# Two full attentions: scores made twice, by rows and with keys on partitions, sums from a ones column in v, near biases as three bfloat16 parts added by TensorE

## The diff under test

Both attentions get a new phase. Heads are worked on in quads. For each head and query tile a "unit" makes the scores by rows, and VectorE only takes the lowest of each row (with bias or mask); the values themselves are discarded. The lows, split in two bfloat16 parts, are turned and put into eight further contraction rows of qT (K_ROWS is 72), with a selecting -1 in kT. Then a "column" makes the scores of 128 keys by 512 queries with the low already subtracted; ScalarE takes the exponential straight from PSUM into pT; TensorE multiplies it with v, which has a column of ones, so the sum comes as a ninth row. Four heads share a PSUM bank in column groups of 32. The output is copied, turned back, and divided. In layer 0 the bias is constant (and made zero) on the one side, constant on the other side (the bias operand of the exponential, "far"), and in the 256 columns between it is split by GpSimd in three bfloat16 parts that TensorE adds with an identity matmul. In layer 1 the diagonal block gets its mask by such a matmul. Units of the next quad are spread between the columns of the present one; the units of the first quad run ahead of all columns. The output phase has one output matrix of 128 rows in place of four stacked ones. The diff, cut to its core:

```diff
@@ -289,21 +289,18 @@
             eng.wait_ge(full_ready[n], BANKS)
-            source = full[n][:].rearrange("p (t n) -> p t n", n=P)
-            if n == 0 and buckets is not None:
-                source = source[:, :, ::-1]
-            by_tile = [x[:].rearrange("p (t n) -> p t n", n=P) for x in (part[n][0], rest[n])]
-            eng.tensor_copy(by_tile[0], source).then_inc(parts_ready[n], 1)
+            source = full[n][:, ::-1] if n == 0 and buckets is not None else full[n][:]
+            eng.tensor_copy(part[n][0][:], source).then_inc(parts_ready[n], 1)
             eng.wait_ge(parts_ready[n], 1)
-            eng.tensor_tensor(by_tile[1], source, by_tile[0], ALU.subtract)
+            eng.tensor_tensor(rest[n][:], source, part[n][0][:], ALU.subtract)
             eng.drain()
             eng.tensor_copy(part[n][1][:], rest[n][:]).then_inc(parts_ready[n], 1)
...
-                sp.wait_ge(vec_ready, 4)
-                sp.dma_start(vec_dram, vec[:]).then_inc(stored, 16)
+                sp.wait_ge(above_ready, 1)
+                sp.dma_start(vec_dram, above[:]).then_inc(stored, 16)
...
+            if buckets is not None:
+                dve.wait_ge(vec_ready, 4)
+                dve.tensor_scalar(above[:], vec[:], vec[:, 2 * L - 1:2 * L], None, ALU.subtract).then_inc(above_ready, 1)
...
+Q4 = 4
+FAR = 6 * P
+NP_NEAR = 3
+NEAR = 2 * P
+AUG, K_ROWS = 64, 72
+def column_attention_phase(nc, S, name, heads, causal, operands, v_sb, O, w_out, bias_rows=None):
...
+    D = E // heads
+    QUADS, HALVES = heads // Q4, L // BANK
+    PER = BANK // P
+    steps = [(hf, kt) for hf in range(HALVES) for kt in range(PER * (hf + 1) if causal else NT)]
+    units = [(hf, qt, hh) for hf in range(HALVES) for qt in range(PER * hf, PER * hf + PER) for hh in range(Q4)]
+    NS, NU = len(steps), len(units)
+    OPS, BIASES, PT = 3, 2, 3
+    def first_col(i):
+        hf, kt = steps[i]
+        return max(0, P * kt - BANK * hf) if causal else 0
+    def far_cols(i):
+        hf, kt = steps[i]
+        return min(BANK, max(0, FAR - P * kt - BANK * hf))
+    def near_cols(i):
+        hf, kt = steps[i]
+        return (far_cols(i), min(BANK, max(0, FAR + NEAR - P * kt - BANK * hf))) if bias_rows is not None else (0, 0)
...
+                    if g >= OPS:
+                        sp.wait_ge(columns, column_use(step_of(g - OPS + 1, 0) - 1, hh) + 1)
+                    for dst, dram in ((qT[b], operands[0]), (kT[b], operands[1])):
+                        for j in range(NP3):
+                            sp.dma_start(dst[j * D:(j + 1) * D, :], dram[j, h * D:(h + 1) * D, :]).then_inc(qk_ready[b], 16)
+                    sp.dma_start(qT[b][NP3 * D:K_ROWS, :], zero[NP3 * D:K_ROWS, :]).then_inc(qk_ready[b], 16)
+                    if bias_rows is not None:
+                        if g >= BIASES:
+                            sp.wait_ge(lows, (g - BIASES + 1) * NU)
+                            sp.wait_ge(far_ready, Q4 * (g - BIASES) + hh + 1)
+                        row = bias_rows[h, :]
+                        sp.dma_start(bias[bias_slot(g, hh)][:], bass.AP(row.tensor, row.offset, [[1, P], [1, BIAS_COLS]])).then_inc(bias_ready[bias_slot(g, hh)], 16)
+                        if g >= OPS:
+                            sp.wait_ge(parted, 3 * (Q4 * (g - OPS) + hh + 1))
+                        sp.dma_start(near[b][:], bass.AP(row.tensor, row.offset + FAR, [[1, P], [1, NEAR]])).then_inc(near_ready[b], 16)
+            w, w_dram = w_out
+            sp.dma_start(w, w_dram).then_inc(w_loaded, 16)
+            sp.wait_ge(w_loaded, 16)
...
+                        pool.wait_ge(bias_ready[bias_slot(g, hh)], 16 * (g // BIASES + 1))
+                        pool.tensor_scalar(far[:, h:h + 1], bias[bias_slot(g, hh)][:, 0:1], -1.0, None, ALU.mult).then_inc(far_ready, 1)
+                    pool.drain()
+                    for hh in range(Q4):
+                        b = op_slot(g, hh)
+                        x, to = near[b][:], near_parts[b]
...
+                        pool.wait_ge(near_ready[b], 16 * (g // OPS + 1))
+                        if g >= OPS:
+                            pool.wait_ge(columns, column_use(step_of(g - OPS + 1, 0) - 1, hh) + 1)
+                        pool.tensor_copy(to[:, 0, :], x).then_inc(parted, 1)
+                        pool.drain()
+                        pool.tensor_tensor(near_rest[:], x, to[:, 0, :], ALU.subtract)
+                        pool.drain()
+                        pool.tensor_copy(to[:, 1, :], near_rest[:]).then_inc(parted, 1)
+                        pool.drain()
+                        pool.tensor_tensor(to[:, 2, :], near_rest[:], to[:, 1, :], ALU.subtract).then_inc(parted, 1)
+                        pool.drain()
+                for hf in range(HALVES):
+                    pool.wait_ge(row_copied, HALVES * g + hf + 1)
+                    cols = slice(hf * BANK, (hf + 1) * BANK)
+                    for hh in range(1, Q4):
+                        pool.tensor_copy(qT[op_slot(g, hh)][AUG:K_ROWS, cols], qT[op_slot(g, 0)][AUG:K_ROWS, cols]).then_inc(rows_done, 1)
...
+            def unit(g, k):
+                hf, qt, hh = units[k]
+                b, use = op_slot(g, hh), g * NU + k
+                if k < Q4:
+                    pe.wait_ge(qk_ready[b], 16 * N_DMA * (g // OPS + 1))
+                    if g == 0 and hh == 0:
+                        pe.wait_ge(k_zeroed, 16 * OPS * Q4)
+                    if g == 0:
+                        pe.wait_ge(sel_ready, hh + 2)
+                    elif g < OPS:
+                        pe.wait_ge(k_ready, Q4 * (g - 1) + hh + 1)
+                if use >= 2:
+                    pe.wait_ge(lows, use - 1)
+                for j in range(0, unit_keys(k), BANK):
+                    m = min(BANK, unit_keys(k) - j)
+                    mm = pe.matmul(ps[:, 2 * (use % 2) + j // BANK, 0:m], qT[b][0:K_ROWS, qt * P:(qt + 1) * P], kT[b][0:K_ROWS, j:j + m], start=True, stop=True)
+                mm.then_inc(scored, 1)
+            def column(g, i, hh):
+                hf, kt = steps[i]
+                n, b, a = step_of(g, i), op_slot(g, hh), first_col(i)
+                use = column_use(n, hh)
+                if kt == 0:
+                    pe.wait_ge(row_copied, HALVES * g + hf + 1)
+                    if hh:
+                        pe.wait_ge(rows_done, (Q4 - 1) * (HALVES * g + hf) + hh)
+                if use >= 2:
+                    pe.wait_ge(p_ready, use - 1)
+                out, diagonal = ps[:, 4 + use % 2, :], causal and kt // PER == hf
+                nb, ne = near_cols(i)
+                mm = pe.matmul(out[:, a:BANK], kT[b][0:K_ROWS, kt * P:(kt + 1) * P], qT[b][0:K_ROWS, hf * BANK + a:(hf + 1) * BANK], start=True,
+                               stop=not diagonal and ne == nb)
+                if ne > nb:
+                    at = nb + BANK * hf - (FAR - P * kt)
+                    pe.wait_ge(parted, NP_NEAR * (Q4 * g + hh + 1))
+                    for part in range(NP_NEAR):
+                        mm = pe.matmul(out[:, nb:ne], ident_b[:], near_parts[b][:, part, at:at + ne - nb], start=False, stop=part == NP_NEAR - 1)
+                if diagonal:
+                    mm = pe.matmul(out[:, a:a + P], ident_b[:], after_b[:], start=False, stop=True)
+                mm.then_inc(columns, 1)
+            def product(n):
+                g, i = divmod(n, NS)
+                hf, kt = steps[i]
+                a = first_col(i)
+                if n == 0:
+                    pe.wait_ge(v_ready, 1)
+                if kt == 0 and (g or hf):
+                    pe.wait_ge(u_ready, HALVES * g + hf)
+                for hh in range(Q4):
+                    pe.wait_ge(p_ready, column_use(n, hh) + 1)
+                    mm = pe.matmul(ps[hh * 32:hh * 32 + D + 1, 6, a:BANK], v[:, kt, Q4 * g + hh, :], pT[n % PT][:, hh, a:BANK],
...
+            def turn_rows(g, hf):
+                pe.wait_ge(rows_ready, HALVES * g + hf + 1)
+                misc_free("rows", g, hf)
+                for j in range(PER):
+                    mm = pe.matmul(ps[AUG:K_ROWS, 7, j * P:(j + 1) * P], rows[:, g % 2, PER * hf + j, :, :].rearrange("p h s -> p (h s)"), S.ident[:], start=True, stop=True)
+                mm.then_inc(rows_turned, 1)
+            def turn_out(g, hf):
+                pe.wait_ge(u_ready, HALVES * g + hf + 1)
+                misc_free("out", g, hf)
+                    mm = pe.transpose(ps[:, 7, j * P:(j + 1) * P], U[:, hf, j * P:(j + 1) * P], S.ident[:])
+                mm.then_inc(u_turned, 1)
+            for k in range(NU):
+                unit(0, k)
+            for g, hf in rows_before:
+                turn_rows(g, hf)
+            for n in range(QUADS * NS + 2):
+                g, i = divmod(n, NS)
+                if g < QUADS:
+                    begin, end = (unit_end[i - 1] if i else 0), unit_end[i]
+                    ks = list(range(begin, end)) if g + 1 < QUADS else []
+                    for hh in range(Q4):
```

(136 more changed lines are left out.)

131 lines of the change are left out of this document (added).

## The computation

```python
# layer 0, attention: not causal, a bias by relative position
q, k, v = proj(wq, bq), proj(wk, bk), proj(wv, bv)          # 16 heads, head_dim 8
scores = einsum('bhqd,bhkd->bhqk', q, k) / sqrt(8)
n = i_query - j_key           # bucket: 0 for n <= 0, n itself below 16, logarithmic above, at most 31
attn = softmax(scores + rel_bias[bucket(n)])
out = einsum('bhqk,bhkd->bhqd', attn, v) @ wo.T + bo
# layer 1, attention: causal, no bias
scores = where(tril, einsum('bhqd,bhkd->bhqk', q, k) / sqrt(8), -inf)
out = einsum('bhqk,bhkd->bhqd', softmax(scores), v) @ Wo
```

## Where the time went without the edit

| | value |
|---|---|
| time, median of 3 runs | 3291.7 us (3269.86 to 3421.09) |
| span of the profiled execution | 3237.9 us (a time of that same execution is not shown; the fastest timed one took 3269.86 us) |
| busy share of the span: PE, DVE, ACT, POOL | 81%, 66%, 60%, 26% |
| layer 0 attention, first scores to last products | 48.0 to 344 us |
| its output phase | 345.7 to about 369 us |
| layer 1 attention, first scores to last products | 779.9 to 985 us |
| its output phase | 986.5 to about 1005 us |
| spans of the eight cores | 3222.7 to 3237.9 us |
| granted TensorE clock, median of die 0 and of die 1 | 0.892, 0.890 |

### Profiler output for the unedited kernel

The page is one execution under the profiler, slowest core; times in us unless marked ns, Lnnn a source line. Parts: engine busy times, 40 slices in busy tenths (PEclk is TensorE's granted clock), DMA queues, the critical chain, the costliest instruction groups (busy, mean ns, idle before and its releaser), DMA issues. The chain is left out here.

```text
span 3237.9 us, 53443 instructions; the slowest of 8 cores (3222.7 to 3237.9 us)
## 1 busy us (share of the span) xinstructions
PE 2608.9 (81%) x17024; PEld 1827.9 (56%) x17024; DVE 2130.9 (66%) x6060; ACT 1951.3 (60%) x4650; POOL 828.3 (26%) x797
## 2 busy tenths in 40 slices
PE   6999587874995234699999999979448989989896
PEld 3555366662554122366666666656336777777775
DVE  4999477665993999267777777622335666666664
ACT  4999376753881232267777777623216777777773
POOL 1000245421000488100000000000035555555550
PEclk7999799996996666589999999989658999999997
DMA  3222100001000122211011101010020000000000
GB/s 99 68 67 63 64 1 1 1 1 52 17 20 18 39 78 78 54 28 28 16 28 28 29 14 35 1 53 1 17 78 2 27 28 13 23 15 27 8 1 4
DMA packets 77087, 99.27 MB, mean 31 GB/s; under 512 B 11181, under 2 KB 60890, under 8 KB 75610
## 3 DMA queue, kind: packets, MB, share of 16 engines
q1 hardware_dynamic: 76554, 95.33, 10.2%
q0 software_dynamic: 256, 0.52, 0.1%
HBM read 70.73 MB, written 25.10 MB: 30 GB/s over the span
## 5 line engine op out<-in xcount | busy, mean ns | idle before, releaser
L578 PE MATMUL l2a_att_ps<-l2a_att_kT,l2a_att_qT 68*128 68x512 f32 (+3 forms) x1536 | 579.3, 517 | 18.2 <-DMA l2a_att_kT<-l2a_k_node 18.2
L578 PEld LDWEIGHTS l2a_att_ps<-l2a_att_kT,l2a_att_qT 68*128 68x128 f32 x1536 | 275.1, 199 | 232.5 <-issue 202.0
L652 ACT ACTIVATE l2a_att_other<-l2a_att_ps 128x512 f32<-128x512 f32 (+3 forms) x384 | 184.7, 490 | 243.6 <-PE l2a_att_ps L578 243.6
L713 DVE TENSOR_TENSOR l2a_att_s<-l2a_att_ps,l2a_att_other 128x512 f32<-128x512 f32 (+3 forms) x384 | 208.5, 555 | 155.4 <-ACT l2a_att_other L652 151.9
L718 DVE CUSTOM_DVE_ANT_0 l2a_att_s<-l2a_att_s,mask 128x128 f32<-128x128 f32 (+7 forms) x256 | 194.2, 759 | 34.8 <-issue 1.4
L1285 DVE CUSTOM_DVE_ANT_0 l3f_layers_s<-l3f_layers_ps,l3f_layers_mask 128x160 f32<-128x160 f32 x384 | 108.8, 321 | 145.8 <-PE l3f_layers_ps L1127 139.5
L641 ACT ACTIVATE l2a_att_s<-l2a_att_s,l2a_att_least 128x128 f32<-128x128 f32 (+7 forms) x256 | 197.8, 773 | 0.0
L548 POOL COPY l2a_att_weight<-l2a_weight 128x16 f32<-128x16 f32 x16 | 10.6, 665 | 691.6 <-PE l2a_att_ps L609 691.5
L1247 ACT ACTIVATE l3f_layers_s<-l3f_layers_s,l3f_layers_low 128x160 f32<-128x160 f32 x384 | 160.3, 418 | 16.0 <-DVE l3f_layers_low L1285 14.5
L1076 PE MATMUL l3f_layers_ps<-l3f_layers_wqkv,l3f_layers_hT 128*128 128x512 f32 x288 | 157.2, 687 | 14.8 <-DMA l3f_layers_wqkv<-in_L_ffn_Wqkv 14.1
L1148 PE MATMUL l3f_layers_ps<-l3f_layers_v,l3f_layers_pT 128*128 128x64 f32 x768 | 142.5, 268 | 31.6 <-ACT l3f_layers_pT L1261 30.3
(11 more groups left out here) (531 smaller groups left out, 6819.2 us busy)
## 6 DMA issues: line engine op xcount, KB each, us to landing
l0a_att_bias<-l0a_vec SPq DMA_DIRECT2D x16, 960.0 KB
l3f_layers_wqkv<-in_L_ffn_Wqkv SPq DMA_DIRECT2D x6, 1536.0 KB, 6.6
l2a_q<-l2a_route_q_stage SPq DMA_DIRECT2D x8, 1024.0 KB, 5.3
l2a_k<-l2a_route_k_stage SPq DMA_DIRECT2D x8, 1024.0 KB, 5.3
l2a_att_qT<-l2a_q SPq DMA_DIRECT2D x16, 512.0 KB
l2a_att_kT<-l2a_k SPq DMA_DIRECT2D x16, 512.0 KB
l2f_w<-in_L_ffn_W SPq DMA_DIRECT2D x2, 2048.0 KB
l3f_layers_wo<-in_L_ffn_Wo SPq DMA_DIRECT2D x6, 512.0 KB, 4.3
```

The costliest lines, as they stand in the source:

```text
L578: mm = pe.matmul(banks[:, c, 0:w], qT[b][0:K, at:at + P], kT[b][0:K, c * L + k0:c * L + k0 + w], start=True, stop=True)
L652: act.activation(other[:, use % 2, 0:w], unit_banks(use)[:, 1, 0:w], ACT.Copy).then_inc(other_ready, 1)
L713: dve.tensor_tensor(x[:, k0:k0 + w], banks[:, 0, 0:w], other[:, use % 2, 0:w], ALU.min).then_inc(unit_read, 1)
```

## Expected

Both attentions were taken as bound by PE, DVE and ACT at once. Savings of 46 us (layer 0), 55 us (layer 1) and about 10 us (output phases), with the projection gaining a few microseconds, gave about -108 us: 3184 us, range 3130 to 3245.

## Timing with the edit

New time over old: 1.0103, so slower.

The kernel after took 3279.79 us (median of 20 runs, 3269.83 to 3339.12), the kernel before 3275.32 us in the same comparison (20 runs, 3237.32 to 3480.35). The ratio is 1.0103, with a 95% interval of 1.0078 to 1.0128: slower by about 1%, 33 us.

A forecast was written before the change was run, and what follows sets the result against it.

The forecast's parts named there:

- its parts, 46, 55 and 10 us: Savings forecast for layer 0's attention (46 us), layer 1's attention (55 us) and both output phases together (about 10 us).
- That VectorE and ScalarE are relieved: Layer 0: VectorE keeps 155 us of lows, loses scaling and evacuation; ScalarE loses 149 us, keeps 154 us of exponentials.
- The step of layer 0's loop: Layer 0's column loop: TensorE near 2.9 us a step, 64 steps of about 3.0 us, 192 us.
- The step of layer 1's loop: Layer 1's column loop: 48 steps of about 2.5 us, 120 us.
- The front: First quad's rows run alone: 42 us in layer 0, with biases some 8 us later, and 27 us in layer 1.
- The output phases: Output phases of both layers: each loses 48 of 64 matmuls, saving about 10 us together.
- The way to the other side: Both loops: columns wait in turn, steps take 4.3 and 3.8 us, kernel 3330 us; slower by over 2% had 0.04.

## Afterwards

### Why the prediction was wrong

Forecast were 3184 us, faster by 108 us (its parts, 46, 55 and 10 us, come to 111); measured is a kernel slower by 1% (ratio 1.0103, interval 1.0078 to 1.0128). The main cause: the change took both attentions from three engines that worked side by side to a loop in which TensorE's work and its waits for ScalarE stand one behind the other, and put a stretch in front in which almost nothing runs. On core 1, counted from the end of the projection, layer 0's loop of 64 steps takes 252 us and its front 89 us, 341 us together, where the old pipeline with its loads took 310 us; in layer 1 it is 161 and 81 us against 228 us. Against the forecast the two loops are 52 and 41 us longer and the two fronts 25 and 31 us, 149 us in all, and from 108 us faster to 33 us slower are 141 us.

**That VectorE and ScalarE are relieved: right, and of no use.** They are 186 and 198 us less busy over the kernel, and busy for 45 of 70 us in the loop.

**The step of layer 0's loop: this term failed.** The forecast put TensorE's work in a step at about 2.9 us and the step at 3.0 us, so it left 0.1 us for waiting on two banks; with its turns the loop came to about 200 us. It took 252 us, 3.9 us a step: 3.3 us of work and 0.6 us in which TensorE waits or has the lower clock. (The work is summed from start-to-start distances at full clock.) So the larger part of the miss, some 40 us, is waiting, and some 12 us are work that was summed too low. A step with full near parts is 4.31 us, of which TensorE works about 4.2: 0.98 us for the four heads' float32 products, 0.88 for columns, 1.32 for near parts, about 1.0 for two row units. A step with columns and products alone takes 2.92 us for 1.86 us of work: ScalarE is idle while the products run, and TensorE waits while the exponentials run. The forecast gave its 2.9 us as one number, so which of its terms was low cannot be read from it.

Runs bear out both halves. With the near parts made twice the loop took 286 us on core 1, 35 us more for 40 us of work, so in those steps TensorE's work is the limit. With the near parts left out it took 236 to 238 us on the three cores whose clock stayed near full, 15 to 17 us less for the same 40 us, so behind that work stands the round trip from column to exponential. With bfloat16 products a step at full clock lost about the 0.66 us that the products save (4.31 us became 3.48 to 3.73, 3.36 us became 2.70), since nothing else goes on beside them. More banks for columns were tried only together with fewer for the rows, which made the loop 34 to 41 us longer; what more column banks alone would give stays open.

**The step of layer 1's loop.** Forecast was 2.5 us a step, 120 us; measured are 153 to 165 us on the eight cores, 3.2 to 3.4 us a step. TensorE's work there sums to about 112 us, less than the whole forecast, so here the work was not put too low: what was left out is 40 to 50 us in which TensorE waits, mostly for an exponential, or has the lower clock (0.85 to 0.95 over the loop). No run separates the two. With bfloat16 products the clock fell to 0.63 to 0.68 and the loop stayed where it was.

**The front.** Forecast was that the first quad's rows run alone for 42 and 27 us, with 8 us more for biases in layer 0. With the 14 and 23 us from the projection to the first scores of the kernel before, that puts the first column 64 and 50 us behind the projection. On core 1 it comes after 89 and 81 us, 25 and 31 us later. The step that failed is the loads, which were given 8 us in layer 0 and nothing in layer 1: the first four units need four heads, and each takes 13 to 15 DMA issues of about 0.46 us on one queue, behind 12 issues for zeroes (7.4 us). With six issues joined into one, layer 1's first column came after 61 us, 20 of the 31 us earlier on core 1 (12 to 20 us over the cores), so the issues are the larger part of the delay there; the zeroes were not tried. Layer 0's came at most 9 us earlier; 4 x 960 KB of bias have to pass there before the rows can go on (DMA share 0.81 for 68 us), and that this is the rest is argued from the trace and not tried.

**The output phases.** Forecast to save 10 us together; layer 0's took 24 us as before, layer 1's 15.3 us and not 18.0. The matmuls went, but turning the output came in their place (1.8 us), and TensorE comes into layer 0's phase at the lower level of its clock (granted 0.52 over the phase; 1.00 before in its first 6 us): the eight matmuls with the output matrix and the eight with the bias took 11.6 us, where 32 and eight took 12.3 us before. The rest of the phase is VectorE's normalisation, 8.5 us.

**The way to the other side was named, and came out near the truth partly by luck.** It said that columns queue behind TensorE's other work and the exponential two before, that a step takes 4.3 us in layer 0 and 3.8 us in layer 1, and that the kernel takes 3330 us, 38 us more than before. The queueing is what the traces show, and steps with full near parts do take 4.31 us. But the mean steps are 3.9 and 3.2 to 3.4 us, so its two loops are together about 45 us too long, and the fronts that it left as they were are 56 us too short. The forecast's 12% for a time within 2% of the kernel before is where the measured one lies. The sum should have been written out term by term. For the products the kernel before had a near row, a job's products over 1024 columns in 0.57 us (core 7, from their start to the next matmul's), so that 2048 columns come to about 1.1 us, an estimate from it; measured are 0.98.

```profile
154.28 0.64 PE L609 MATMUL l0a_att_ps<-l0a_att_pT,l0a_att_v 128*32 128x128 f32 x16
154.85 0.60 PE L575 MATMUL l0a_att_ps<-l0a_att_kT,l0a_att_qT 128*128 128x512 bf16 x2
```

### What to carry to other kernels

Relieving two of three balanced engines gains nothing if the third gets more work, or if the three no longer overlap: write out the third engine's step term by term from start-to-start distances, not from busy shares, and then walk through it once more for what each instruction waits for with the buffers there are. A phase that runs ahead of the pipeline has to be costed with its loads: count issues on the queue (0.46 us each here) times the units that must all be there before the first consumer can start. Where matmuls are taken away, read the granted clock before and after, on all cores: the saving may go into a lower clock.

### What the runs showed of the hardware

- With bfloat16 products, which give TensorE less work, the granted clock over layer 1's loop was 0.63 to 0.68 on all eight cores and not 0.85 to 0.95, and the loop's length hardly changed (154 to 161 against 153 to 165 us), though PE stayed as busy in the records (120 of 130 us on core 5, before 120 of 136). TensorE's waits for other engines were at most 1.0 us each in that loop on core 5.
- Without the near parts, cores of one run had 0.98 and 0.78 over the same 200 us, with loops of 236 and 276 us. That the missing work did it is not shown.
- A DMA issue took about 0.46 us of the queue for 16 KB, and 0.42 to 0.58 us, as a rule, for 96 KB; in layer 0, with the transfers busy, some took up to 2.8 us.
- Narrow float32 products of four heads, side by side in column groups of 32, cost 0.98 us for 4 x 512 columns, 0.48 ns a column; in bfloat16 0.32 us, a third, where a quarter had been expected.
